# Edge terms, constant rows and first weight splits rearranged at the head of a decoder layer

## What was changed

- The first three taps of pair 0 no longer wait for the edge terms; only its edge add does. The product of a later pair waits for the three taps that read the same bank, and not for the edge add.
- GpSimd makes the edge terms between the second and the third weight remainder instead of after the third.
- VectorE copies the constant rows of pairs 0 to 13; ScalarE copies those of 14 to 18 and of 19 to 23 in two pieces of 68 rows by 640, the first ahead of pair 2's scaling, the second ahead of the first exponential. TensorE waits for them at pair 4.
- B's and C's weights are rounded, and their remainders made, one after the other instead of together.
- In the attention the four attends of a tile stand in one row, with the output product of the tile before ahead of them instead of in their middle.

```diff
+EYE_BY_ACT = (14, 19, 24)
@@ conv_in(k), TensorE
-                    pe.wait_ge(s["tap"], TAPS * (k if k >= PRE else k - 1))
+                    pe.wait_ge(s["tap"], TAPS * (k if k >= PRE else k - 1) - 1)
@@ difference(k), TensorE
                 if k == BATCH:
                     pe.wait_ge(s["sta_in2"], 16 * 4)
+                    pe.wait_ge(s["mask_act"], 2)
@@ B and C, TensorE
-            pe.wait_ge(s["aux_lo"], 2)
-            for b, lo in ((bank[3], 0), (bank[4], N)):
+            for i, (b, lo) in enumerate(((bank[3], 0), (bank[4], N))):
+                pe.wait_ge(s["aux_lo"], i + 2)
@@ attention, TensorE (twice, for tiles n - 1 and n)
-                attend(n - 1, 0)
-                attend(n - 1, 1)
                 attn_out(n - 2)
-                attend(n - 1, 2)
-                attend(n - 1, 3)
+                for g in range(GROUPS4):
+                    attend(n - 1, g)
@@ ScalarE
+            def constant_rows(i):
+                ks = slice(EYE_BY_ACT[i], EYE_BY_ACT[i + 1])
+                act.activation(sta[0:R_CONST, ks], spread(raw_eye[:], 1, EYE_BY_ACT[i + 1] - EYE_BY_ACT[i]), ACT.Copy
+                               ).then_inc(s["mask_act"], 1)
...
-            act.activation(aux_hi[:, :, 0:2 * N], aux_raw[:, :, 0:2 * N], ACT.Copy).then_inc(s["aux_hi"], 1)
+            for lo in (0, N):
+                act.activation(aux_hi[:, :, lo:lo + N], aux_raw[:, :, lo:lo + N], ACT.Copy).then_inc(s["aux_hi"], 1)
...
+            act.wait_ge(s["eye_in"], 16)
+            constant_rows(0)
             for k in range(2, PRE):
                 conv(k)
                 round_wx(k + X_SPLIT - 1)
             round_zh(1)
+            constant_rows(1)
             for k in range(BATCH):
                 decay(k)
@@ VectorE
-            dve.tensor_copy(sta[0:R_CONST], spread(raw_eye[:], 1, PAIRS)).then_inc(s["mask"], 1)
+            dve.tensor_copy(sta[0:R_CONST, 0:EYE_BY_ACT[0]], spread(raw_eye[:], 1, EYE_BY_ACT[0])).then_inc(s["mask"], 1)
@@ taps(k), VectorE
                 dve.wait_ge(s["tap"], TAPS * k + TAPS - 1)
+                if k == 0:
+                    dve.wait_ge(s["edge"], 9)
                 first = a3[:, :, 0:TAPS - 1]
...
-            dve.wait_ge(s["edge"], 9)
             taps(0)
@@ GpSimd
-            for i, (c, into) in enumerate(((slice(2 * N, AUX), slice(C_DT, C_DT + DT_ROWS)), (slice(0, 2 * N), slice(0, 2 * N)))):
+            for i, (c, into) in enumerate(((slice(2 * N, AUX), slice(C_DT, C_DT + DT_ROWS)), (slice(0, N), slice(0, N)),
+                                           (slice(N, 2 * N), slice(N, 2 * N)))):
...
             rest_wx(0)
             rest_wx(1)
-            rest_wx(2)
             pool.wait_ge(s["par_in"], 16)
...
             assert steps[0] == 9
+            rest_wx(2)
```

More of the change, by code:

```diff
@@ L118, in program @@
         names = (
-            "norm_in par_in x_in0 x_in1 x_in2 x_in3 id_in aux_in dtp_in eb_first mask_in eye_in ctx_in tab_in wx_in0 wx_in1 wx_in2 wx_in3 zr_in0 zr_in1 zr_in2 "
+            "norm_in par_in x_in0 x_in1 x_in2 x_in3 id_in aux_in mask_act dtp_in eb_first mask_in eye_in ctx_in tab_in wx_in0 wx_in1 wx_in2 wx_in3 zr_in0 zr_in1 zr_in2 "
             "wo_in0 wo_in1 wo_in2 wo_in3 rows_out ec_out sta_in sta_in2 mov_in0 mov_in1 eb_in0 eb_in1 xw_in fw_in "
@@ L887, in _ @@
             probs_to_keys(n, 3)
-            attend(n, 0)
-            attend(n, 1)
             attn_out(n - 1)
-            attend(n, 2)
-            attend(n, 3)
+            for g in range(GROUPS4):
+                attend(n, g)
             pe.wait_ge(s["w_lo"], 2 * KT)
```

## What the kernel has to compute

```python
# 1. state-space mixer: 48 heads of 64, state 128, 4 taps
proj = rms(x) @ in_proj_w.T                     # z, xc, B, C, dt
xc = silu(conv_b + sum(conv_w[k] * xp[:, :, k:k+s] for k in range(4)))   # xp begins with conv_state
dt = softplus(dt + dt_bias); A = -exp(A_log)
h = exp(A*dt_t) * h + B_t x_t;  y_t = C_t h + D x_t      # over 64 positions
x = layernorm(x + x + (rms(y) * silu(z)) @ out_proj_w.T)
# 2. cross attention: 32 heads of 8, with rotary positions
x = layernorm(x + softmax(q k / sqrt(8)) v @ Wout + bout)
# 3. gated MLP with integer weights, 704 wide
x = layernorm(x + down(silu(gate(x)) * up(x)))
```

## Where the time went without the edit

| what | value |
|---|---|
| time, median of 3 runs | 263.72 us (262.69 to 264.49) |
| the profiled execution's own time | 263.41 us |
| its span, slowest core | 261.5 us |
| busy: TensorE matmul | 247.2 us, 94% |
| busy: VectorE, GpSimd, ScalarE | 207.3, 178.2, 160.7 us |
| chain that ended last: TensorE, VectorE, ScalarE, GpSimd | 76%, 8%, 6%, 4% |
| TensorE's wait ahead of the B product, ended by GpSimd's remainder | 0.35 us |
| ScalarE copy of 128x256, 128x512 from the timeline | 0.41, 0.60 us |

### One profiled run, no edit

The page is one execution under the profiler, slowest core; times in us unless marked ns, Lnnn a source line. Parts: engine busy times, 40 slices in busy tenths (PEclk is TensorE's granted clock), DMA queues, the critical chain, the costliest instruction groups (busy, mean ns, idle before and its releaser), DMA issues.

```text
span 261.5 us, 6203 instructions; the slowest of 8 cores (259.4 to 261.5 us)
## 1 busy us (share of the span) xinstructions
PE 247.2 (94%) x2305; PEld 203.1 (78%) x2305; DVE 207.3 (79%) x358; ACT 160.7 (61%) x320; POOL 178.2 (68%) x181
## 2 busy tenths in 40 slices
PE   8797898999999999999999999998998999999993
PEld 8585666788887888888888888776886788899992
DVE  0697988699979886898698988998379889556575
ACT  4665876855785489547955595345326878943440
POOL 3396994599999983999299949995865784301011
PEclk9999999999999999999999999999999999999999
DMA  6932796766745563444333321500000000000002
GB/s 139 272 121 69 131 172 151 171 187 180 189 131 146 145 186 113 128 97 137 91 110 113 99 89 53 133 20 3 0 4 0 3 3 3 4 0 3 1 3 80
DMA packets 19272, 24.03 MB, mean 92 GB/s; under 512 B 3954, under 2 KB 16214, under 8 KB 19242
## 3 DMA queue, kind: packets, MB, share of 16 engines
q1 hardware_dynamic: 18538, 22.94, 34.1%
q10 hardware_dynamic: 704, 0.69, 1.1%
HBM read 22.80 MB, written 0.82 MB: 90 GB/s over the span
## 4 chain that ended last, share of the span: by engine, by line
PE 76%; DVE 8%; ACT 6%; POOL 4%; issue 3%; DMA 3%; SPq 0%; POOLq 0%; ACTq 0%
PE psum L446 35%; PE psum L557 14%; PE psum L536 5%; PE psum L509 3%; PE psum L767 3%; PE psum L818 3%; DMA ident<-k_ident 3%; DVE acc L1255 3%; PE psum L803 2%; PE psum L790 2%; PE psum L836 2%; POOL wx L1528 2%; PE psum L492 1%; PE psum L704 1%; ACT e_sb L934 1%
## 5 line engine op out<-in xcount | busy, mean ns | idle before, releaser
L1255 DVE SCALAR_TENSOR_TENSOR acc<-psum,par,acc 128x504 f32<-128x504 f32 (+2 forms) x72 | 52.8, 733 | 8.9 <-ACT acc L941 5.3
L557 PE MATMUL psum<-wo_raw,yz 128*128 128x256 f32 x192 | 45.6, 380 | 0.0
L557 PEld LDWEIGHTS psum<-wo_raw,yz 128*128 128x128 f32 x192 | 35.8, 190 | 5.0
L446 PE MATMUL psum<-xh,zh 128*128 128x512 f32 x96 | 37.6, 432 | 1.6 <-DVE yz L1308 1.6
L446 PE MATMUL psum<-xh,wx 128*128 128x512 f32 x96 | 35.8, 414 | 1.5 <-DVE acc L1259 1.5
L1552 POOL TENSOR_TENSOR e_sb<-e_sb,gd 128x512 f32<-128x512 f32 x24 | 33.5, 1394 | 1.8
L1528 POOL TENSOR_TENSOR wx<-wx_raw,wx 128x256 fp32r<-128x256 f32 x24 | 20.1, 844 | 21.3 <-ACT wx L919 21.1
L1544 POOL TENSOR_TENSOR gd<-g_sb,dd 128x512 f32<-128x512 f32 x24 | 31.5, 1311 | 0.5
L1615 POOL TENSOR_TENSOR ssq<-ssq,sq 128x512 f32<-128x512 f32 x22 | 30.3, 1378 | 1.5 <-ACT sq L1020 1.5
L1524 POOL TENSOR_TENSOR rl<-rl,mhalf 128x1 f32<-128x1 f32 (+2 forms) x9 | 5.7, 628 | 37.7 <-DVE rl L1358 37.7
L1024 ACT ACTIVATE psum<-psum 128x512 f32<-128x512 f32 x24 | 14.0, 582 | 23.5 <-PE psum L446 23.5
(11 more groups left out here) (198 smaller groups left out, 610.3 us busy)
## 6 DMA issues: line engine op xcount, KB each, us to landing
eb<-ec_rows SPq DMA_DIRECT2D x22, 256.0 KB, 4.5
zr_raw<-zr SPq DMA_DIRECT2D x24, 192.0 KB, 3.8
wx_raw<-wx SPq DMA_DIRECT2D x24, 128.0 KB, 5.0
wo_raw<-wo SPq DMA_DIRECT2D x24, 128.0 KB, 2.4
raw<-f_w SPq DMA_DIRECT2D x4, 352.0 KB, 5.0
raw_d<-f_wd SPq DMA_DIRECT2D x3, 256.0 KB, 3.4
eb<-ec_rows SPq DMA_DIRECT2D x4, 128.0 KB, 5.0
out<-xo SPq DMA_DIRECT2D x4, 128.0 KB, 1.7
```

What stands on the lines that cost most here:

```text
L446: last = pe.matmul(into, lhs, rhs, start=i == 0, stop=i == len(parts) - 1)
L557: last = pe.matmul(b_o[t // 2][:, t % 2 * D:(t % 2 + 1) * D], yz[:, k % 2, t * P:(t + 1) * P], wo_raw[:, k % O_RAW], start=k == 0 and t % ...
L1255: dve.scalar_tensor_tensor(a3[:, :, j:S], x3[:, :, 0:S - j], par[:, k, TAPS - 1 - j:TAPS - j], a3[:, :, j:S], ALU.mult, ALU.add).then_inc( ...
```

## On the chip

The kernel now needs 0.89% less time.

The changed kernel takes 261.61 us (median of 8 runs, against 263.81 us for the kernel before on the same chip): a ratio of 0.9911, 95% interval 0.9887 to 0.9935, so 1.7 to 3.0 us less. Two of its eight runs were disturbed ones (292 and 293 us), left out of the ratio; the other six have a median of 261.54 us. The forecast was 261.8 us. The profiled execution took 260.26 us; its slowest core has a span of 258.5 us, before 261.5 us.

The account below looks back on a forecast made before the run. One chain from the first 30 us was to bound the kernel, with TensorE gapless after about 42 us. TensorE's key products limited the gain: 263.7 - 1.9 = 261.8 us, range 260.5 to 263.3 us; the attention was put at 0 to 0.1 us.

Parts of the forecast that it names:

- the shorter copy of constant rows: VectorE, head: copying 14 of 24 pairs was to take about 1.3 us instead of 2.16 us.
- the head's term: First 30 us: the input product of pair 2 starts near 21.9 instead of 23.79 us, a gain of 1.9 us.
- The taps lose their wait: VectorE, pair 0: three taps no longer wait for GpSimd's edges and end near 20.95 instead of 23.4 us.
- The taps' own gain: VectorE, pair 0: the taps were put 2.7 us earlier, of which only 1.9 us was to count.
- The limit after the change: TensorE, head: key products, from about 19.95 us and 1.99 us long, hold pair 2's input product until near 21.9 us.
- B and C in two parts: TensorE, head: splitting them takes about 0.3 us off the wait ahead of B, moving the key products earlier.
- the decay sums behind it: VectorE, behind the constant-row copy: these sums move up by 0.65 us, since ScalarE's logarithm then ends last.
- ScalarE's second piece: ScalarE, before the first exponential: copying these constant rows costs an estimated 0.7 us and barely fits its 0.79 us idle.
- The attention: TensorE, attention: attends only trade places with an output product of 1.07 us, a gain of 0 to 0.1 us.
- The way to slower: Head: decay-row transfer or stretched GpSimd step holds the chain, ScalarE's 0.7 us adds: 264.4 us; slower by over 1%: 0.05.

## Review

### Why the prediction was right, and where it was not

The main cause of the measured 2.2 us: the three taps of the first pair start 2.8 us earlier, 1.9 of them because they no longer stand behind the nine small edge steps of GpSimd and 0.9 because VectorE is sooner done with what stands ahead of them (0.5 of these through the shorter copy of constant rows); 2.02 us of the 2.8 reach the point from which TensorE is full. From ScalarE's first rounding of x to that point (the head) every core took 31.7 us before and 29.7 us after. The waits moved alone bring 1.10 us of it; the shorter copy brings 0.83 us on six of eight cores. A second cause, which was forecast at next to nothing, is the order in the attention, 0.81 us. The time forecast was 261.8 us and 261.61 was measured. The size of the head's term was good, though its limit was the wrong one; the attention's was mis-sized by 0.7 to 0.8 us, and the scatter of the long middle stage (167.0 to 168.7 us from core to core) is wide enough to hide that.

- **The taps lose their wait: held.** With the waits moved and nothing else changed, the head fell by 1.10 us and the time from 263.4 to 262.1 us (ratio 0.9955, interval 0.9923 to 0.9988). With everything changed except that wait, it fell by 1.59 us. Those add up to more than 2.02 since they remove the same wait twice: the edge terms can stand aside, or come earlier. The taps' own gain was put at 2.7 us, but by the ends named for them, 23.4 us before and 20.95 forecast, it is 2.45; measured were 2.8, counted from the rounding.
- **The limit after the change was named wrongly.** The prediction let TensorE's key products hold the input product of pair 2 until 21.9 us, a gain of 1.9 us, and let that be the gain of the whole head. TensorE's row did hold that product, but the keys began 0.9 us earlier instead of 0.3, and the next product started 1.64 us after they did, not 1.99: it came at 20.93 us, 2.8 us earlier than before if both are counted from the rounding. What set the head lay on VectorE, with GpSimd beside it, and not on TensorE. From the end of VectorE's remainder of pair 0's gate weights to the end of the head it is 16.40 to 16.46 us on 87 of 88 cores in eleven kernels, and that remainder ended 2.03 us earlier. With B's and C's weights kept together TensorE's row reached the gate product 0.2 us later, yet the head grew by 0.05 us alone, as much as the remainder did. GpSimd's next operation begins beside that remainder at an equally fixed place, so which of these two engines carries the head from there on is open.
- **Why not more.** VectorE was held by one addition of 24 elements a partition, the edge add, which took 1.00 us instead of 0.18: it began while GpSimd was working on C's remainder, 1.29 us long, and ended when GpSimd ended. With one wait more, which keeps the two apart, the changed kernel's head fell by another 0.33 us. No term of the forecast's sum stands for it. That 1.9 came close to 2.02 is thus luck: it was worked out from TensorE's keys, and the head hung on VectorE's row.
- **B and C in two parts: mis-sized, and off the path.** It was forecast at 0.3 us; the B product started 0.58 us earlier, and undoing the split cost 0.05 us of the head.
- **The shorter copy of constant rows: right about its neighbour, silent about its reach.** It was forecast at 1.3 us by the number of pairs and took 1.52. On every core of the kernels with the short copy it ended 4.7 to 4.8 us after the rounding, whether it began at 3.21 (1.51 us long) or, on one core, at 3.57 (1.16 us long); GpSimd's first remainder ended at 3.8. So part of its 1.52 us reads as a wait for GpSimd, which doesn't shrink with the pairs. Its worth was expected in the decay sums behind it; it came through GpSimd instead. With VectorE copying all rows, GpSimd's first two weight remainders took 3.30 us instead of 2.28, its work on C and with it the edge add ended 0.8 us later, and the head lost 0.83 us on six cores. On two cores the small edge add began just ahead of GpSimd, took 0.18 us, and the head lost nothing.
- **ScalarE's second piece: held.** 0.72 us for an estimate of 0.7, and behind it ScalarE still idled 0.73 us.
- **The attention: the step that failed.** That the attends only trade places with an output product, for 0 to 0.1 us, took TensorE's time as the sum of its matmuls in any order. With the attention left as before, its stage took 20.13 us on every core; with the changed order 19.32. TensorE changes the shape of its tiles four times per tile of 128 tokens before (twice into the attends, which use tiles of 128x64, and twice out of them), and twice after. With the output product cut in two halves between the attends it changes six times, and the stage took 0.92 us more for the six changes added over three tiles, so about 0.15 us each; two fewer save 0.30 to 0.32 us per tile. 0.12 us were given back as the next scores' row grew from 1.26 to 1.42 us, with 0.04 us less ahead of a transpose; why it grew is open. The matmuls themselves were the same in number and size. Where the transposes pass to the output product, both 128x128, nothing is lost: the first matmul of the product starts 0.11 us after the last transpose does, as the transposes do after one another. Not separated is the shape from the 18 columns of the attends' matmuls, as no run changes one without the other. The Trainium skill, in "TensorEngine Tiling (Array Packing)", section "Key Properties", says that changing the tiling mode drains TensorE; these runs agree, at 0.15 us a change.
- **Of the orders tried this one was the best.** With the four attends first and the output product behind them the changes of shape also became fewer and the tiles shorter, by 0.72 us, but the sums of VectorE came late and TensorE waited 1.25 us for them: the stage took 20.56 us, 0.43 more than before.
- **The way to slower did not come.** Neither the decay rows nor ScalarE held the chain.

### What to carry to other kernels

On a full TensorE, count the places where the tile shape changes, not only the matmuls: group those of one shape, and then look whether another engine gets its input later for it. When a wait is taken off a chain, look at the next small operation on it that reads two tensors from SBUF, and at what GpSimd does in that microsecond; here it made an addition of 0.18 us last up to 1.34, and a hundredth of a microsecond in the start of GpSimd's operation decided it. Measure such changes inside a core, from one fixed instruction to another: here the stages agreed to about 0.1 us where the total time scattered by 1.8. Then look which row keeps a fixed distance to the end of the stage in every kernel: here it was a remainder on VectorE, and not the product on TensorE that showed a wait.

### What was not expected of the hardware

- An addition of 128x24 elements on VectorE, both inputs in SBUF, took 0.18 us alone and 0.96 to 1.34 us when it began with or after a GpSimd operation of 1.3 us, and ended with it. When it began first by 0.006 us or more, it took 0.18 us while GpSimd's took 1.33. The Trainium skill, in "SBUF — State Buffer", section "SBUF: two separate sides", describes the port pair that VectorE and GpSimd share as an exclusive lock, which an operation of VectorE with two inputs in SBUF, or one of GpSimd, holds for its whole length if it starts first; these rows agree.
- In the other direction, read the same way but not tested apart: GpSimd's remainders of two pairs, 0.73 us each alone, took 2.28 us beside a copy of 1.5 us on VectorE and 3.30 us beside one of 2.2 us.
- With everything else equal, cores of one run fell on either side of such a meeting: 0.9 us apart in the head of the same kernel.
- One change of TensorE between 128x64 tiles (matmuls of 18 columns) and 128x128 tiles cost 0.15 us on average.
